# Transformer layer with routed experts on one core: both first layers side by side, output projection turned over

### Which function is being tuned?

```python
xn = layernorm(x)
q, k, v = (einsum('bld,hdk->bhlk', xn, W) + b for W, b in ((Wq, bq), (Wk, bk), (Wv, bv)))
scores = einsum('bhqd,bhkd->bhqk', q, k) / sqrt(64) + causal_mask
attn = softmax(scores, axis=2)
heads = einsum('bhqk,bhkd->bhqd', attn, v).transpose(0, 2, 1, 3).reshape(B, L, -1)
y_attn = heads @ Wc + bc
h1, h3 = xt @ w1[e].T + b1[e], xt @ w3[e].T + b3[e]      # for each chosen expert e
a = swiglu(h1 * h3)
routed = sum over the 2 chosen e of weight[e] * (a @ w2[e].T + b2[e])
shared = swiglu((xt @ sw1.T + sb1) * (xt @ sw3.T + sb3)) @ sw2.T + sb2
out = x + y_attn + routed + shared
```

### Which lines change?

The output projection multiplied with the heads stationary and Wc moving, in plain F32, four products of 128 columns per step. Now Wc is stationary and the heads move, 256 columns at a time; both are divided into two F32R parts, six matmuls per step. VectorE writes the second part of the heads (`heads_rest`) behind ScalarE's copy of the first. The sum in `p_acc` then lies with features on partitions, so each sequence is turned back: VectorE adds the bias into `yT`, TensorE transposes it in two pieces (`turn_y`), ScalarE copies it to `yout` (`copy_y`), and the add to DRAM is issued two steps later than before. Wc is divided once, before the first step.

The two halves of a unit's first layer go to two banks, `p_h` and `p_sa` (a bank of the scores), and stand one behind the other in TensorE's program, behind the query and key projections. The output projection and the value projection follow them, then the transposes and the unit's output. `load_experts`, which reads the expert numbers of a routed unit into registers, stands between the two halves, for the next step's unit. ScalarE does its exponentials of the second key tile behind both copies of h3. Several buffers (`xu`, `act_a`, `yu`, `yT`) now lie in space of `raw`.

```diff
-        wc = sb("wc", [P, PAIRS, P])
+        wc = [sb(f"wc{part}", [P, PAIRS, P], F32R) for part in range(2)]
...
-        out_bias = sb("out_bias", [P, 3, P])
+        out_bias = sb("out_bias", [P, 3])
...
-        w13_turns = (2, 3, 6, 7, 10, 11, 14, 15)
-        w2_turns = (18, 19)
+        w13_turns = (2, 4, 6, 8, 10, 12, 14, 16)
+        w2_turns = (18, 20)
...
+        unit_bank = [p_h, p_sa]
...
+        def seq_turned_at(k):
+
+            return k // DS - 1 if k % DS == DS - 1 and DS <= k < LAST + DS else None
...
-                act.activation(headsT[:, k % 2, :], p_o[:, :], ACT.Copy).then_inc(heads_ready, 1)
+                act.activation(headsT[0][:, k % 2, :], p_o[:, :], ACT.Copy).then_inc(heads_hi, 1)
...
+            def copy_y(b, last):
+                if last.routed:
+                    act.wait_ge(aT_ready, last.r + 1)
+                act.wait_ge(y_turned, b + 1)
+                if b >= 2:
+                    act.wait_ge(added, 16 * (adds_of_seq[b - 2] + 1))
+                act.activation(yout[b % 2][:, :, :].rearrange("p t d -> p (t d)"), p_o[:, L:2 * L], ACT.Copy).then_inc(y_ready, 1)
...
                 exps(k, 0)
                 exps(k, 1)
                 heads_evac(k - 1)
+                qk_evac(k + 1, 1)
+                qk_evac(k + 1, 0)
                 if u.there:
                     copy_h3(u, 0)
-                qk_evac(k + 1, 0)
                 if stats_at(k - 1) == GROUPS // 2 - 1:
                     take_root(1)
                 if u.there:
-                    exps(k, 2)
-                    qk_evac(k + 1, 1)
-                    exps(k, 3)
                     copy_h3(u, 1)
-                else:
-                    qk_evac(k + 1, 1)
-                    exps(k, 2)
-                    exps(k, 3)
+                exps(k, 2)
+                exps(k, 3)
                 if duo(k - 1).routed:
-                    evac_aT(duo(k - 1), duo(k + 1))
+                    evac_aT(duo(k - 1), duo(k + 1), seq_turned_at(k))
                 if duo(k + 1).routed:
                     split_xu(duo(k + 1))
+                if seq_turned_at(k) is not None:
+                    copy_y(seq_turned_at(k), duo(k - 1))
...
+                if duo(k - 1).there:
+                    pe.wait_ge(hgl_done, 2 * duo(k - 1).n + 2)
...
-                pe.wait_ge(heads_ready, k + 1)
+                pe.wait_ge(heads_lo, k + 1)
                 if d == 0 and b:
-                    pe.wait_ge(y_ready, b)
+                    pe.wait_ge(yT_ready, b)
                 for x in range(2):
-                    for tt in range(KT):
-                        ins = pe.matmul(p_acc[:, tt * P:(tt + 1) * P], headsT[:, k % 2, x * L + tt * P:x * L + (tt + 1) * P], wc[:, 2 * d + x, :],
-                                        start=(d == 0 and x == 0 and tt == 0), stop=False, skip_group_check=True)
+                    ins = three(p_acc[:, 0:L], [w[:, 2 * d + x, :] for w in wc], [t[:, k % 2, x * L:(x + 1) * L] for t in headsT],
+                                start=(d == 0 and x == 0), stop=False, skip_group_check=True)
                 ins.then_inc(wc_done, 1)
 
+            def turn_y(b):
+
+                pe.wait_ge(yT_ready, b + 1)
+                for i in range(2):
+                    ins = pe.transpose(p_o[:, L + i * P:L + (i + 1) * P], yT[:, i * P:(i + 1) * P], ident[:, :])
+                ins.then_inc(y_turned, 1)
...
             def unit_in(u, i, k):
-                if u.n or i:
-                    pe.wait_ge(hgl_done, 2 * u.n + i)
+                if i == 0 and u.n:
+                    pe.wait_ge(hgl_done, 2 * u.n - 1)
+                if i == 1:
+                    pe.wait_ge(masked, 4 * k + 1)
...
                 if u.shared:
                     for w in range(2):
                         cols = slice((4 * E + 2 * w + i) * P, (4 * E + 2 * w + i + 1) * P)
-                        ins = three(p_h[:, w * L:(w + 1) * L], [t[:, cols] for t in w13],
+                        ins = three(unit_bank[i][:, w * L:(w + 1) * L], [t[:, cols] for t in w13],
                                     [xT[u.b % 2][:, part, :] for part in range(2)], start=True, stop=True, skip_group_check=True)
...
             def unit_out(u, k):
                 if u.shared:
                     pe.wait_ge(shared_ready, u.b + 1)
-                    for i in range(2):
-                        ins = pe.matmul(p_acc[:, i * P:(i + 1) * P], aT[:, u.n % 2, i, :], w2T[:, E * P:], start=False, stop=False,
-                                        skip_group_check=True)
-                    ins.then_inc(out_done, 1)
+                    pe.matmul(p_acc[:, 0:L], w2T[:, E * P:], aT[:, u.n % 2].rearrange("p i d -> p (i d)"), start=False, stop=False,
+                              skip_group_check=True).then_inc(out_done, 1)
...
             def dstep(k):
                 u = duo(k)
-                if u.routed:
-                    load_experts(u)
                 scores(k)
                 values(k - 1)
+                project_qk(k + 1, 1)
+                project_qk(k + 1, 0)
                 if u.there:
                     unit_in(u, 0, k)
-                project_qk(k + 1, 0)
-                project_qk(k + 1, 1)
-                out_projection(k - 2)
+                load_experts(duo(k + 1))
                 if u.there:
                     unit_in(u, 1, k)
+                out_projection(k - 2)
                 if group_at(k - 1) is not None:
                     gate(group_at(k - 1))
-                if duo(k - 1).routed or duo(k + 1).routed or k in w13_turns or k in w2_turns:
-                    pe.wait_ge(heads_ready, k)
+                project_v(k)
+                if duo(k - 1).routed or duo(k + 1).routed or k in w13_turns or k in w2_turns or seq_turned_at(k) is not None:
+                    pe.wait_ge(heads_lo, min(k, LAST))
                 if duo(k - 1).routed:
                     unit_turn(duo(k - 1))
                 if duo(k + 1).routed:
                     turn_xu(duo(k + 1))
+                if seq_turned_at(k) is not None:
+                    turn_y(seq_turned_at(k))
                 if k in w13_turns:
                     turn_w13(at(w13_turns, k), p_o)
...
-                project_v(k)
...
             def finish(b):
                 dve.wait_ge(wc_done, DS * (b + 1))
-                if b >= 2:
-                    dve.wait_ge(added, 16 * (adds_of_seq[b - 2] + 1))
-                dve.tensor_tensor(yout[b % 2][:, :, :], p_acc[:, 0:L].rearrange("p (t d) -> p t d", t=KT),
-                                  out_bias[:, 2, :].unsqueeze(1).to_broadcast([P, KT, P]), ALU.add).then_inc(y_ready, 1)
+                if b >= 1:
+                    dve.wait_ge(y_turned, b)
+                dve.tensor_scalar(yT[:, :], p_acc[:, 0:L], out_bias[:, 2:3], None, ALU.add).then_inc(yT_ready, 1)
+
+            def heads_rest(k):
+                if not 0 <= k < LAST:
+                    return
+                dve.wait_ge(heads_hi, k + 1)
+                if k >= 2:
+                    dve.wait_ge(wc_done, k - 1)
+                dve.tensor_tensor(headsT[1][:, k % 2, :], p_o[:, :], headsT[0][:, k % 2, :].bitcast(F32), ALU.subtract).then_inc(heads_lo, 1)
...
+                heads_rest(k - 1)
                 for h in range(HALVES):
                     route_early(h, k)
                 if u.there:
                     unit_product(u, 0)
                     unit_product(u, 1)
+                    unit_clip(u)
+                    unit_clip_linear(u)
+                invert_denom(k)
+                scale_values(k)
                 if duo(k + 1).routed:
                     split_xu(duo(k + 1))
-                invert_denom(k)
-                scale_values(k)
-                if u.there:
-                    unit_clip(u)
-                    unit_clip_linear(u)
```

More of the change, by code:

```diff
@@ L50, in order_of_adds @@
     of_tile, of_seq, n = {}, {}, 0
-    for k in range(DS * end + 3):
+    for k in range(DS * end + 5):
         if Duo(k - 3, end).routed:
@@ L55, in order_of_adds @@
                 n += 1
-        if k % DS == 2 and k > DS:
-            of_seq[k // DS - 1] = n
+        if k % DS == 0 and k >= 2 * DS:
+            of_seq[k // DS - 2] = n
             n += 1
@@ L164, in build @@
         xT = [sb(f"xT{par}", [P, 2, L], F32R) for par in range(2)]
+        yT = raw[:, 1, 1024 - L:1024]
         yout = [sb(f"yout{par}", [P, KT, P]) for par in range(2)]
         qk = sb("qk", [P, 2, 2, L])
-        masked_s = sb("masked_s", [P, 2, 2, SW])
+        masked_flat = sb("masked_s", [P, 4 * SW])
+        masked_s = masked_flat[:, :].rearrange("p (x h l) -> p x h l", x=2, h=2)
+        wc_raw = masked_flat[:, 0:PAIRS * P].rearrange("p (c n) -> p c n", n=P)
         probs = sb("probs", [P, 2, 2, 2, SW])
@@ L173, in build @@
         vs = sb("vs", [P, 2, KT, 2 * P])
-        headsT = sb("headsT", [P, 2, 2 * L])
-        xu = sb("xu", [P, 2, 2, P])
+        headsT = [sb(f"headsT{part}", [P, 2, 2 * L], F32R) for part in range(2)]
```

(74 more changed lines are left out.)

11 lines of the change are left out of this document (6 added, 5 removed).

### What does the profiler show before the change?

How to read it: one execution, slowest core, us unless ns; L and a number is a source line. 1 busy time by engine, 2 the same in 40 slices (tenths; PEclk the granted TensorE clock), 3 DMA queues, 4 the chain that set the end, 5 groups by cost and what they waited for, 6 DMA issues and landing times.

```text
span 1183.2 us, 29397 instructions
## 1 busy us (share of the span) xinstructions
PE 1093.5 (92%) x9344; PEld 952.5 (81%) x9344; DVE 733.2 (62%) x3362; ACT 848.8 (72%) x3086; POOL 584.6 (49%) x562
## 2 busy tenths in 40 slices
PE   3777988898899999999999999999999999999996
PEld 2676877787788888888888888888888888888885
DVE  6554676457666665656666566665666656566662
ACT  2555756666578777787877878787787777878784
POOL 2312215876346666666666654355445544444532
PEclk9798989999999999999999999999999999999998
DMA  9455422331012222222221222322222222222213
GB/s 235 139 170 156 130 64 51 94 79 22 19 33 35 40 27 35 38 40 37 37 31 28 40 42 39 104 37 30 34 39 40 39 35 37 28 34 39 39 17 88
DMA packets 91316, 68.02 MB, mean 57 GB/s; under 512 B 17858, under 2 KB 84837, under 8 KB 91022
## 3 DMA queue, kind: packets, MB, share of 16 engines
q0 software_dynamic: 38208, 23.38, 15.4%
q1 hardware_dynamic: 44638, 38.57, 10.8%
q10 hardware_dynamic: 8320, 4.19, 1.4%
HBM read 39.45 MB, written 35.01 MB: 63 GB/s over the span
## 4 chain that ended last, share of the span: by engine, by line
PE 78%; ACT 6%; issue 6%; DVE 5%; POOL 2%; DMA 2%; SPq 0%; POOLq 0%; ACTq 0%; DVEq 0%
PE p_o L910 14%; PE p_sa L855 8%; PE p_acc L924 8%; PE p_h L756 6%; PE p_v L756 5%; PE p_v L758 4%; PE p_v L757 4%; PE p_sk L860 4%; PE p_h L757 4%; PE p_h L758 4%; ACT probs L658 4%; PE p_sb L855 3%; PE p_qk L983 3%; PE p_qk L756 2%; PE p_qk L757 2%
## 5 line engine op out<-in xcount | busy, mean ns | idle before, releaser
L658 ACT ACTIVATE probs<-masked_s,neg_max 128x256 f32<-128x256 f32 (+1 forms) x1024 | 454.2, 447 | 113.0 <-DVE neg_max L1226 112.8
L560 POOL DMA_INDIRECT sum_dram<-yu,slots x144 | 228.8, 1589 | 278.7 <-DMA sum_dram<-yu,slots 149.3
L1261 DVE TENSOR_TENSOR hgl<-p_h,h 128x256 f32<-128x256 f32 x208 | 88.4, 425 | 313.1 <-ACT h L678 313.0
L910 PE MATMUL p_o<-probs,vs 128*64 128x256 f32 (+1 forms) x2048 | 198.6, 337 | 4.5 <-DVE vs L1244 2.4
L658 ACT ACTIVATION_READ_ACCUMULATOR probs<-masked_s,neg_max 128x1 f32 x1024 | 196.5, 192 | 0.0
L910 PEld LDWEIGHTS p_o<-probs,vs 128*64 128x64 f32 x2048 | 129.9, 139 | 61.1 <-issue 11.4
L860 PE MATMUL p_sk<-qk 64*128 64x128 f32 x1024 | 174.0, 292 | 0.0
L547 POOL DMA_INDIRECT xu<-xn_dram,slots x144 | 143.3, 995 | 55.2 <-issue 42.6
L855 PE MATMUL p_sa<-qk 64*128 64x256 f32 x512 | 148.7, 412 | 15.0 <-issue 14.6
L536 POOL DMA_INDIRECT slots_dram<-pairs,slot_row x128 | 125.9, 983 | 70.2 <-issue 37.7
L682 ACT ACTIVATE th<-gmin 128x256 f32<-128x256 f32 x104 | 43.3, 417 | 155.3 <-DVE gmin L1265 155.3
(11 more groups left out here) (198 smaller groups left out, 2732.5 us busy)
## 6 DMA issues: line engine op xcount, KB each, us to landing
xnT_dram<-xnT SPq DMA_DIRECT2D x32, 256.0 KB, 2.6
xT<-xnT_dram SPq DMA_DIRECT2D x30, 256.0 KB
xg<-in_L_attn_source SPq DMA_DIRECT2D x16, 256.0 KB, 3.0
xs<-in_L_attn_source ACTq DMA_DIRECT2D x8, 512.0 KB, 7.0
xn_dram<-xg SPq DMA_DIRECT2D x16, 256.0 KB, 3.3
sum_dram<-yout POOLq DMA_DIRECT2D x32, 128.0 KB
xu<-xn_dram,slots POOLq DMA_INDIRECT x144
sum_dram<-yu,slots POOLq DMA_INDIRECT x144
```

Of the source, the lines that this page charges most:

```text
L560: pool.indirect_dma_start(out=sum_dram[:, :], out_offset=bass.IndirectOffsetOnAxis(ap=slots[:, 2 * u.r + i, 0:1].bitcast(U32), axis=0), in ...
L658: ins = act.activation(probs[:, k % 2, x, hh, cols], masked_s[:, x, hh, cols], ACT.Exp, bias=neg_max[:, x, hh, kt:kt + 1], scale=-1.0, acc ...
L910: ins = pe.matmul(p_o[rows, x * L + kt * P:(x + 1) * L], vs[:, k % 2, kt, x * P + DK * hh:x * P + DK * (hh + 1)], probs[:, k % 2, x, hh, Q ...
```

### How long did it take before?

| what | value |
| --- | --- |
| median of 3 runs | 1184.5 us |
| profiled execution, its own time | 1184.9 us |
| its span in the trace | 1183.2 us |
| TensorE matmuls busy | 1093.5 us (92%) |
| TensorE weight loads busy | 952.5 us (81%) |
| ScalarE busy | 848.8 us (72%) |
| VectorE busy | 733.2 us (62%) |
| GpSimd busy | 584.6 us (49%) |
| TensorE matmuls busy from 600 to 850 us | 245.22 us of 250.00, granted clock 1.00 |
| ScalarE, VectorE busy in the same stretch | 195.14 us, 159.26 us |
| chain that ended last | PE 78%, ACT 6%, issue 6%, DVE 5% |

### What did the forecast say?

TensorE was taken to bound the kernel, busy 245.22 of 250.00 us in the middle at full clock. The sum was 1184.5 - 32 + 6 - 10 + 4 + 4, about 1157 us, range 1142 to 1176.

### Faster or slower?

The edit saved 2.9% of the run time.

The changed kernel takes 1150.24 us, the median of 4 runs (1149.39 to 1151.01), beside 1184.81 us of the kernel before in the same session. The ratio is 0.9707, with a 95% interval from 0.9688 to 0.9726: it is 34.6 us faster. The profiled execution took 1150.63 us and has a span of 1148.6 us.

What follows compares the result with a forecast made beforehand.

Steps and rivals of the forecast that it cites:

- the saving of the matmuls: TensorE's steps: 0.27 us less in each of 104 steps with a unit, about 0.19 in the other 24, some 32 us.
- the gap: Start of steps behind a read of expert numbers: reading earlier removes half of perhaps 15 to 25 us, 10 us.
- The projection's own saving: Output projection: six divided matmuls take about 0.70 us instead of 0.81, 0.11 us less per step.
- The dearer first divided matmul behind it: First divided matmul behind plain F32 ones: 0.20 us where others take 0.11 to 0.12, some 0.08 more.
- the entry of the value projection: Entries from plain to divided matmuls, some 0.08 us each: three per step become one, 0.16 us less.
- The transposes of y: Turning back each sequence on TensorE: adds 0.2 us for each of 32 sequences, 6 us.
- The stages before and behind: Start and end work adds about 4 us; before the routed stage about 4 us of the saving is lost.
- The rival, slower by a longer chain through ScalarE and VectorE: Routed steps: chain overruns the slack by 0.4 us beyond TensorE's saving in 72 steps, about 1,200 us; slower: 0.11.
- The 1.0 us of slack: VectorE's scaled values, ready at 707.97 and used at 708.97: the margin the longer chain would have to overrun.

### Why was the prediction right, and which of its steps missed?

The kernel became 34.6 us faster, from 1184.81 to 1150.24 us; 1157 was predicted, from 1142 to 1176. The direction and the bound were right: TensorE is the limit, busy 796.62 of 800.30 us in the routed stage (steps 28 to 123 of 128) at the full clock. The sum came out near partly by luck, because its terms missed on both sides: the saving of the matmuls was put 8 us too high and the gap 8 us too low.

**The main cause is the new order of the work with two banks for a unit's first layer.** With it alone, and the output projection as before, the kernel took 1157.11 us against 1183.12, so 26.0 us come from there. Its largest part is a gap in TensorE's work that stood in front of the scores in two of the four steps of a sequence, 0.29 us in the one and 0.46 in the other, in 24 sequences: 18 us. The steps ahead of the routed stage, where there are no such gaps, gave another 8.0 us in the profile (272.3 to 264.4).

**The gap: sized at half of 15 to 25 us, given as 10; it was 18, and the reason I gave was only half of it.** I said that reading the expert numbers earlier in TensorE's program would take part of it away. In the changed kernel it wasn't the read that did it: with the read alone put back in front of the scores the median steps were as long as in the changed kernel, with no gap. The time was 1155.85 us; its profiled execution, 1161.38 us, had one stall at a gather that cost 7.8 us. What closed the gap is the lead of TensorE's program: how long before a matmul starts the last wait in front of it has ended, and so how far ahead the instructions behind it can be prepared. In the old order the program waited in front of the value projection for ScalarE's copy of queries and keys out of the bank `p_v`, which in the step shown ended 0.21 us before the projection began. In the kernel before, that copy moved ahead of two exponentials, alone, made the lead 0.83 us, and the gap was gone with TensorE's program unchanged; the read moved ahead of that wait, alone, closed it as well. And behind the stall at the gather, where the lead was nothing and the read stood in front of the scores, a gap of 0.99 us appeared in the new order too, once. In the changed kernel the same copy (of `p_v`) ends 1.36 us before the value projection (650.70 and 652.06), because the query and key projections come before the unit and ScalarE copies both at once. The profile has no row for what the program does in the gap, so that it is register work is concluded from these edits, not seen. The Trainium skill, "TensorE: Matmul & The Clock Gate", section "Architectural detail: the array is 16× 32×32, not 1× 128×128", gives TensorE a queue of 64 instructions, which would be where such a lead is kept; no run here shows that number.

**The two banks and the order let the kernel keep that gain.** The two single edits of the kernel before closed the whole gap of 18 us but brought only 8.8 and 6.1. With the gap gone, the next thing in time was the second half of the unit waiting for the first half's product in the shared bank, in two of four steps (the product ended at 675.86, the matmul started at 676.01). With the copy moved, the steps that grew give back 5.3 us, and the steps ahead of the routed stage 3.3; with the read moved, 9.3 and 3.7, and there the copy out of `p_v` held up the fourth step as well. In the changed kernel the second half has its own bank, and the blocks follow at 0.70 us without such a wait. The new order with one bank did not run, so what each of the two is worth stays open.

**The projection's own saving, 0.11 us in 0.81 per step, was right** (0.71 measured). Turned over without being divided it saved only 0.03 us together with its neighbour, so the gain is from the division. The dearer first divided matmul behind it went away too (0.12 us where it was 0.20), and the two together are the 0.19 us per step that were measured.

**The step that failed outright is the entry of the value projection.** I counted 0.08 us for each place where a divided matmul follows a plain one, three per step before and one after. With the value projection moved back behind the transposes, one such place more in each step, the routed stage took 801.1 us, where 96 steps at 0.08 would make it 808. The transposes in front took 0.14 us instead of 0.22. The 0.08 us is only shifted from one block to the other: so 0.27 us per step was 0.19, and about 8 us of the 32 were not there. The same shows with the new order and the old projection: the first layer with the query and key projections fell from 3.02 to 2.92 us, and the transposes grew from 0.14 to 0.22.

**The transposes of y** were put at 6 us, 0.2 in each of 32 sequences, and that was nearly right. In the fourth step of a sequence the block of transposes takes 0.44 us, and 0.22 with the old projection in the new order; 0.22 x 32 is 7 us.

**The stages before and behind.** I allowed 4 us for the ends and 4 us of saving lost ahead of the routed stage. The end grew by 4.2 us. About 1.0 us of it lies before the last add is issued. The other 3.2 us lie between the last add and the last copy out, 6.8 us instead of 3.6. The add now starts 1.9 us after the last copy but one was issued, where it was 5.4 us; that they get in each other's way is argued from these times and wasn't tried. Ahead of the routed stage the change brought 2.3 us; with the old projection in the new order that stage was 264.4 us instead of 270.0. So the new projection loses some 5.6 us there, about twice the 2.7 by which that stage differs between the changed kernel and the one with only the value projection moved (267.3). VectorE's second part of the heads isn't the reason: with the projection turned over but not divided, so without it, the stage still took 269.3 us. What the two have in common is the turning back of y by TensorE and ScalarE. Each of these is one profile, and which wait it is stays open.

**The rival, slower by a longer chain through ScalarE and VectorE, didn't occur**, although VectorE does 0.69 us more per step. The 1.0 us of slack in front of the values that I read was that of the best place in a sequence: by the step's place it was 0.70, 0.82, 0.98 and 0.39 us before and is 0.93, 0.93, 0.73 and 0.82 now.

Re-added with the measured terms: 0.19 x 128 = 24 us for the projection with its neighbour, 18 for the gap, less 7 for the transposes, 4.2 at the end and about 2 that the early stage does not give, is 29 us. Another 1.5 us lie in the first step of the routed stage (12.54 to 11.00 us). Some 2 us lie in the fourth steps, where the query and key projections, the transposes and the value projection together took 0.09 us more than in the other steps and no longer do. The last 2 us or so of the 34.6 stay open.

### What carries over to other kernels?

Where a full engine shows small gaps with the releaser "issue", look upstream for the last semaphore wait that ends just before its matmul starts: it may cost nothing itself, but it takes the lead away with which register reads and computed addresses behind it are hidden. Move whoever releases it (here one copy ahead of two exponentials), or move the register read ahead of it, and then look which shared buffer binds next. Price a block by the distance between starts over the whole group with its neighbours: a dearer first matmul may be paid back by the block in front.

### What did the runs show of the hardware that I had not expected?

Two plain transposes took 0.22 us to the next start in front of plain F32 matmuls and 0.14 us in front of a divided one, whose own first matmul then took 0.20 us instead of 0.12. In the form with two plain F32 products of 256 columns, the same exchange was larger: 0.68 us for the block and 0.30 us for the first divided matmul behind it. By the Trainium skill, "Perfetto Trace Analysis", section "Tensor Engine Instruction (MATMUL, LD_WEIGHTS)", a TensorE row starts where the instruction begins to fetch its data and ends at an estimate; rows of 0.28 us that follow each other at 0.12 agree with that, and warn against reading a single row as a cost.

The gap shrank as the lead grew. In the kernel before, TensorE has 0.21 us more of transposes in front of the value projection in the first step of a sequence than in the second; there the lead is 0.44 us and the gap 0.29, in the second step 0.22 and 0.46. With ScalarE's copy moved ahead, the medians of the lead in these two steps were 1.09 and 0.81 us, and there was no gap.

A stall here cost about twice its wait. With the read of the expert numbers put back in front of the scores, a gather that came 3.6 us late lengthened two steps by 7.8 us: 3.6 of waiting, a gap of 0.99 in front of the scores, and then the granted clock at 0.50, the 1.2 GHz level, from 753.3 to 756.0 us:

```profile
753.30:756.00 2.70, 2.68 (x16) 2.50 (x16) 0.49 (x3) 0.00 (x0) 0.98 (x1) 0.50 0.30 30
```
